# Square-matrix loads in pieces of 256 KB, issued by two engines instead of one

### What does this kernel compute?

```python
# 1. attention over a graph: seven 1024x1024 matrices, transposed in the products
q = x @ wq.T + bq; k = x @ wk.T + bk; v = x @ wv.T + bv
q2 = q @ wiq.T + biq; k2 = k @ wik.T + bik; v2 = v @ wiv.T + biv
attn = softmax(q2 @ k2.T * scale + mask)      # 16 heads of 64
x = x + (attn @ v2) @ wo.T + bo               # input: layernorm(x)
# 2. experts: E=8, D=1024, H=2736
h = silu(xs @ Wg[e] + bg[e]) * (xs @ W1[e] + b1[e])
out = out + we[:, e:e+1] * (h @ W2[e] + b2[e])
# 3. graph convolution: one 1024x1024 matrix W, transposed in the product
h = einsum('nd,od->no', x, W) + b             # then gather, scale, segment_sum
# 4. int8 product with rhs of 1024x1024
```

### What was edited?

A piece holds eight row blocks instead of four, so a half takes 8 transfers of 256 KB instead of 16 of 128 KB. SyncE issues the pieces of quadrants 0 and 2, ScalarE those of quadrants 3 and 1. ScalarE issues its pieces of the first two halves first of all, those of the third and fourth after its copy of the transposed input, and those of later halves each ahead of the copy of a product.

```diff
-    PIECE = 4
+    PIECE = 8
+    SP_QUADRANTS, ACT_QUADRANTS = (0, 2), (3, 1)
...
+        def pieces(i, quadrants):
+
+            m, hf, s, nb = LOAD_ORDER[i // 2], i % 2, i % HSLOTS, HALF // B
+            w = SQUARES[m].rearrange("(o b) (q i) -> q b o i", b=B, q=Q)
+            dst = ring[:, s, :].rearrange("p (o i) -> p o i", i=QF)
+            return [(dst[B * q:B * (q + 1), o:o + PIECE, :], w[q, :, hf * nb + o:hf * nb + o + PIECE, :])
+                    for o in range(0, nb, PIECE) for q in quadrants]
...
-                w = SQUARES[m].rearrange("(o b) (q i) -> q b o i", b=B, q=Q)
-                dst = ring[:, s, :].rearrange("p (o i) -> p o i", i=QF)
-                nb = HALF // B
-                for o in range(0, nb, PIECE):
-                    for q in (0, 2, 1, 3):
-                        sp.dma_start(dst[B * q:B * (q + 1), o:o + PIECE, :],
-                                     w[q, :, hf * nb + o:hf * nb + o + PIECE, :]).then_inc(s_full[s], 16)
+                for to, rows in pieces(i, SP_QUADRANTS):
+                    sp.dma_start(to, rows).then_inc(s_full[s], 16)
...
+            def load_half(i):
+
+                s = i % HSLOTS
+                if i >= HSLOTS:
+                    act.wait_ge(s_wt, i - HSLOTS + 1)
+                for to, rows in pieces(i, ACT_QUADRANTS):
+                    nc.scalar.dma_start(to, rows).then_inc(s_full[s], 16)
+
+            load_half(0)
+            load_half(1)
             deviation(0)
             take(("x0", 1), aT[:, HC:KD, :], tbank[1][:, 0:HC * N].rearrange("p (k n) -> p k n", n=N))
+            load_half(2)
+            load_half(3)
...
             for m in range(LIV):
+                load_half(2 * m + HSLOTS)
                 take_product(m, 0)
                 if m == 0:
                     take(("edges", 0), eT, tbank[3][:, 0:4 * EC].rearrange("p (a c) -> p a c", c=EC))
+                load_half(2 * m + HSLOTS + 1)
                 take_product(m, 1)
```

### Where does the old version spend its time?

How to read it: one execution, slowest core, us unless ns; L and a number is a source line. 1 busy time by engine, 2 the same in 40 slices (tenths; PEclk the granted TensorE clock), 3 DMA queues, 4 the chain that set the end, 5 groups by cost and what they waited for, 6 DMA issues and landing times.

```text
span 1003.3 us, 13599 instructions
## 1 busy us (share of the span) xinstructions
PE 934.0 (93%) x4858; PEld 699.3 (70%) x4858; DVE 863.2 (86%) x875; ACT 646.7 (64%) x707; POOL 145.7 (15%) x103
## 2 busy tenths in 40 slices
PE   0999997999999999999999899999999999999985
PEld 0999853677767776777776677766776677677753
DVE  4586956589989999899889988999898999898974
ACT  0021254578687778777877687778777887787740
POOL 1440000001400140042003200310040014001400
PEclk9899997899999999999999999999999999999977
DMA  9999995399999999989998999899989998999700
GB/s 201 249 254 255 262 380 181 122 336 331 339 362 377 329 339 378 371 309 363 380 367 276 341 378 365 297 357 372 373 294 364 370 360 310 370 371 365 239 1 16
DMA packets 165535, 308.57 MB, mean 308 GB/s; under 512 B 6595, under 2 KB 76659, under 8 KB 165508
## 3 DMA queue, kind: packets, MB, share of 16 engines
q1 hardware_dynamic: 165508, 308.22, 90.8%
HBM read 307.80 MB, written 0.39 MB: 307 GB/s over the span
## 4 chain that ended last, share of the span: by engine, by line
PE 32%; DVE 26%; DMA 18%; issue 12%; ACT 8%; SPq 4%; DVEq 0%; ACTq 0%
DVE w_lo L956 20%; PE bank L1301 18%; DMA ring<-in_L_ffn_W_dram 12%; PE bank L1171 6%; ACT w_hi L645 5%; DMA ring<-in_L_ffn_Wg_dram 5%; SPq L460 3%; PE bank L1178 3%; DVE arena L1035 1%; PE bank L1337 1%; DVE hid L1017 1%; DVE h_lo L1030 1%; PE bank L1437 1%; ACT silu L680 1%; DVE w_lo L1075 0%
## 5 line engine op out<-in xcount | busy, mean ns | idle before, releaser
L956 DVE TENSOR_TENSOR w_lo<-ring,w_hi 128x2048 fp32r<-128x2048 f32 (+3 forms) x288 | 612.2, 2161 | 53.9 <-ACT w_hi L645 53.4
L645 ACT CAST w_hi<-ring 128x2048 fp32r<-128x2048 f32 (+3 forms) x288 | 497.0, 1742 | 125.6 <-DMA ring<-in_L_ffn_Wg_dram 57.3
L1301 PE MATMUL bank<-w_hi,x_hi 128*96 128x512 f32 (+2 forms) x784 | 293.3, 374 | 8.5 <-DVE w_lo L956 6.8
L1301 PE MATMUL bank<-w_lo,x_hi 128*96 128x512 f32 (+2 forms) x784 | 291.9, 372 | 0.0
L1301 PE MATMUL bank<-w_hi,x_lo 128*96 128x512 f32 (+2 forms) x784 | 291.0, 371 | 0.0
L1301 PEld LDWEIGHTS bank<-w_hi,x_hi 128*96 128x96 f32 x784 | 127.5, 163 | 55.4 <-DVE w_lo L956 10.4
L1301 PEld LDWEIGHTS bank<-w_hi,x_lo 128*96 128x96 f32 x784 | 127.7, 163 | 40.0
L1301 PEld LDWEIGHTS bank<-w_lo,x_hi 128*96 128x96 f32 x784 | 127.5, 163 | 39.5 <-issue 0.5
L1301 PE MATMUL bank<-w_hi,h_hi 128*96 128x512 f32 (+1 forms) x352 | 142.2, 404 | 11.5 <-DVE w_lo L956 10.8
L1301 PE MATMUL bank<-w_lo,h_hi 128*96 128x512 f32 (+1 forms) x352 | 138.6, 394 | 0.0
L1301 PE MATMUL bank<-w_hi,h_lo 128*96 128x512 f32 (+1 forms) x352 | 138.0, 392 | 0.0
(11 more groups left out here) (183 smaller groups left out, 687.2 us busy)
## 6 DMA issues: line engine op xcount, KB each, us to landing
ring<-in_L_ffn_W_dram SPq DMA_DIRECT2D x64, 2048.0 KB, 9.5
ring<-in_L_ffn_Wg_dram SPq DMA_DIRECT2D x32, 2048.0 KB, 9.5
ring<-in_L_ffn_W_dram SPq DMA_DIRECT2D x16, 1536.0 KB, 8.1
ring<-in_L_ffn_Wg_dram SPq DMA_DIRECT2D x8, 1536.0 KB, 9.1
ring<-in_L_ffn_Wg_dram SPq DMA_DIRECT2D x8, 1216.0 KB, 7.2
ring<-in_L_ffn_W_dram SPq DMA_DIRECT2D x8, 1216.0 KB, 6.9
ring<-in_L_ffn_W_dram SPq DMA_DIRECT2D x8, 1024.0 KB, 6.8
ring<-in_L_gnn_wq_dram SPq DMA_DIRECT2D x32, 128.0 KB, 4.7
```

The costliest lines, as they stand in the source:

```text
L645: nc.scalar.copy(hi, raw).then_inc(s_hi, 1)
L956: nc.vector.tensor_tensor(lo, raw, hi.bitcast(F32), ALU.subtract).then_inc(s_lo, 1)
L1301: last = nc.tensor.matmul(b, x_parts[xp], w_parts[wp], start=(start and i == 0), stop=(stop and i == 2))
```

### How long did it take before?

| | us |
|---|---|
| Time, median of 3 runs | 1007.32 (1006.89 to 1016.2) |
| The profiled execution's own time | 1005.03 |
| Its span | 1003.3 |
| PE busy | 934.0 (93%) |
| DVE busy | 863.2 (86%) |
| ACT busy | 646.7 (64%) |
| DMA, first 140 us | about 250 GB/s |
| DMA, expert stage | 300 to 380 GB/s |

### Faster or slower?

The edit cost 1.0% of the run time.

| | before | after |
|---|---|---|
| Time, median | 1008.61 us (5 runs) | 1022.55 us (5 runs, 1017.34 to 1023.01) |
| Ratio to before | 1 | 1.0104 (95% interval 1.0064 to 1.0144) |
| The profiled execution's own time | 1005.03 | 1017.34 |
| Its span | 1003.3 | 1015.6 |

The ratio used here is the one that has an interval; the quotient of the two medians is larger, 1.0138. Ratios compare fast executions with fast ones; the profiled execution of e_rows_first was in the slower state, so only the order at the start is read from it.

The account below looks back on a forecast made before the run. The prediction took the start, waiting on nearly limiting transfers, and then a busy TensorE as bounds: 1007.3 us less 3 (2 from an earlier first product, 1 from small waits) gave 1004.3 us, range 1000.5 to 1008 (8 chances in 10).

Parts of the forecast that it names:

- a first product 2 us earlier: Start of the kernel: the first product would begin near 25 us instead of 27.29, a gain of 2 us.
- 1 us of small waits gone: Matrix-loading stage: TensorE's small waits behind VectorE's side work may shrink, a gain of another 1 us.
- the transfers, not their issue, were the limit: Loading of the first matrix: transfers are already nearly the limit; a piece takes 4.7 us to land, 0.47 to issue.
- what gates is the start of the first product, not the loads of the middle: From 27.29 us TensorE is busy 24.89 and 24.88 of each 25 us, so earlier later loads gain nothing.
- the second half lands at about 19.5 us, and the small rows come before 22: Start: wq's second half ready at about 19.5 us instead of 21.57, small rows before 22 us instead of 24.37.
- that only the start depends on the loads: Matrix-loading stage, first 140 us or so: only the start waits for loads; earlier loads after the first product gain nothing.
- The rival that I named, 1012 us: First matrices: ScalarE stuck at transfer issues, TensorE waiting some 1 us for each of five; about 1012 us, no separate chance.

Follow-up runs that it names:

- e_rows_first: The changed kernel with the small loads sent first, right after the input, and all pieces of the last matrix loaded by quadrants issued by SyncE; 1020.78 us, ratio 1.0085.

### Why was the prediction wrong?

The forecast was 1004.3 us, within 1000.5 to 1008 us: a first product 2 us earlier, and 1 us of small waits gone.

**The main cause.** The change made the kernel slower by 1.0 per cent (1022.55 us against 1008.61 us; ratio 1.0104 with an interval of 1.0064 to 1.0144, while the medians alone would give 1.0138) because two issuing engines run ahead independently over one stream of transfers that gave no more bytes for it, so that data needed later shared it with data needed first. It did so at two places: the small rows (biases and centroids, which TensorE transposes ahead of the first product) and the first matrix wq at the start, and the last matrix loaded by quadrants (W of the graph convolution) beside wo. With both orders mended (ScalarE's third and fourth half held back until the first and second were transposed, the last matrix issued by SyncE ahead of wo), and with both queues and the pieces of 256 KB kept, the ratio was 0.9985 (0.9946 to 1.0023), 1011.03 us, where the change took 1022.08 us on the same chip. At the last matrix the order cost a wait only with pieces of 256 KB: with pieces of 128 KB, issued even later beside wo, TensorE did not wait.

**Right: the transfers, not their issue, were the limit.** All pieces of wq were issued by 7.3 us instead of 16.4, and it bought nothing: from 40 to 120 us the stream moved 252 GB/s after (244 in a second profile of the change) and 255 before. The Trainium skill says this in "DMA: Bandwidth & Descriptors", section "Issuing engines are not separate DMA queues": transfers started on several engines run on the same 16 DMA engines, and only the issuing time is saved. The trace agrees.

**Right: what gates is the start of the first product, not the loads of the middle.** With the small loads sent one half later in the kernel before, and nothing else changed, the first product began at 34.85 us instead of 27.29 and the ratio was 1.0040 (1.0011 to 1.0069).

**Wrong: the step that failed was "the second half lands at about 19.5 us, and the small rows come before 22".** I took it that the earlier issue would bring both in sooner, and counted the 4 MB of wq as though nothing else were in the stream. But ScalarE issued 2 MB of the next matrix from 10.88 to 21.73 us, ahead of its need, and they moved alongside SyncE's rest. The second half of wq was ready at 25.07 us (21.57 before), and the small rows, which stood in SyncE's queue, reached TensorE at 33.13 us (24.37 before). The last of their loads was issued 1.7 us earlier than before, at 20.34 us, and still they came 8.8 us later. The first product, forecast 2 us earlier, came 8.8 us later, at 36.06 us. With ScalarE's next matrix held back the small rows came at 26.86 us and the second half of wq at 23.34 us: what overtook them was most of the rows' delay, and half of that of wq.

The other half of wq's delay shows that the 2 us of gain had no ground in any order. Larger pieces in one queue had its second half ready at 22.98 us, two queues with the small pieces at 22.04 us; none of the kernels with larger pieces or two queues reached the 21.57 us of before.

In "DMA: Bandwidth & Descriptors", section "Queues, rings and completion order", the Trainium skill says that a DMA engine goes round robin between the queues that have work. The trace fits that, since holding ScalarE's next matrix back brought the small rows in 6.3 us earlier; it does not tell round robin from another way of sharing.

**Part of the late start came back in the change, which I did not count.** Of 8.8 us, 4.2 were regained by the second matrix's product (56.77 us after, 52.19 before). The second block of wq's product took 7.38 us instead of 10.48, at a granted clock of 0.93 from 40 to 60 us instead of 0.77; 2.4 GHz is full speed and 1.2 GHz the other level. The kernel before was at the lower level from 40 to 45 us (granted clock 0.50), after 13 us of products; the change kept 1.00 there. The first block gave 0.4 us, and two waits of 0.3 us behind VectorE were gone, the small waits for which I had put 1 us. That the late start is what kept the clock up is not shown: the second profile of the change has the same 7.38 us, but the kernel with only its small rows sent later, whose first product began at 34.85 us, took 10.57 us for the block, and the kernel with both orders mended, which began at 29.79 us, took 7.38 us.

**Wrong: that only the start depends on the loads.** I had held that the loads behind the first product gate nothing. ScalarE issues its pieces of the last matrix's second half (W of the graph convolution) after the copy of a product, at 117.84 to 120.4 us, although VectorE had freed the slot at 106.1 us, where the transposes of its tenant ended. SyncE, which now had only half of the pieces to send, had begun with the 4 MB of wo at 116.82 us, 6.1 us earlier than before. The last piece landed 23.6 us after its issue; VectorE stood for it until 143.62 us, with a copy behind it that TensorE needed; TensorE waited 6.27 us, and its next transposes took 5.43 us instead of 3.66, some 8 us in all. With this matrix issued by SyncE alone that wait was gone and the time was 1014.4 us, a ratio of 1.0048 instead of 1.0104.

**The two terms are of the size of the whole.** The late rows, put alone into the kernel before, cost 0.40 per cent (0.11 to 0.69); the late last matrix, taken alone out of the change, gave back 0.56 per cent. Together that is 0.96 of the 1.04 measured, but the second is known only to some 0.6 either way, so a match this close is luck.

**The rival that I named, 1012 us, was the wrong way round.** I feared that ScalarE would stand at full queues and take the products late. It did stand at its issues early on (10.85 us for 8 pieces of the next matrix), but TensorE's waits for it in this stage are those of before (1.2 us at most): the first block of wq's product ended at about 45.3 us and ScalarE's copy began at 45.35 us. At the last matrix it was not the issues that delayed the copies, but the copies, being ahead of the issues in program order, that delayed the issues.

**Neither half of the change alone is the whole loss, and neither helps.** Pieces of 256 KB in SyncE's queue alone gave 1.0035 (0.9997 to 1.0073), two queues with pieces of 128 KB 1.0043 (1.0004 to 1.0082). Two attempts at a cure moved the delay: ScalarE's next pieces held back until the small rows were copied gave a first product at 29.66 us, but half a matrix complete only at 46.29 us, and 1.0106 (1.0030 to 1.0182); small loads first, with the last matrix back at SyncE, gave small rows done at 20 us, but wq complete at 35.11 us, and 1.0085 (1.0041 to 1.0129).

### What carries over to other kernels?

Where a transfer stream is limited by the transfers, as here (252 GB/s with two issuing engines, 255 with one), a second issuing engine does not make it faster; it gives up the order. A tile whose pieces come through two queues is complete when the slower queue has reached it, so both must be at the same tile: before a prefetch goes to a second queue, ask which transfer it will share the stream with, and hold it back until that one has been used. And a transfer issue placed behind a copy in an engine's program goes out when that copy does, not when its slot is free (117.84 us here, with the slot free at 106.1).

### What did the runs show of the hardware that was not expected?

- Twice the size of a piece, in one queue and with the same rows of 1 KB, moved the data slower: 231 GB/s instead of 255 from 40 to 120 us, at a DMA share of 1.13 instead of 1.07. The pieces took about 10 us to land instead of 3.4 to 5.2. Why was not tried, and it is one profile; with both queues the same pieces moved 252 GB/s in the change, 244 in its second profile.
- A small transfer can take long to issue behind large ones: with 8 pieces of 256 KB just issued on each of two queues, SyncE's first small load took 1.92 us to issue (1.56 us in a second profile); it took 0.44 us in the kernel before, and 0.45 us with 16 pieces of 128 KB on each of two queues.
- Beside the 4 MB of wo, ScalarE's pieces of 256 KB took 14.7 to 23.6 us to land, those of 128 KB 6.4 to 14.4 us, though the latter were issued later. Why the larger ones fare so much worse there stays open.
